# Cross-attention with a token-shift FFN on one core: the FFN one more tile behind the attention, the query projection moved by half a round, the prologue reordered

## The chip, the core and the metric

The kernel runs on one core of a Trainium2 chip. The metric is the device time of one execution in microseconds (us); several executions are summed up by their median. A core has five engines that each work through their own queue in order and wait for each other by semaphores: TensorE (PE; its weight loads are listed as PEld), VectorE (DVE), ScalarE (ACT), GpSimd (POOL) and SyncE (SP), which here issues most of the transfers.

## The reference, cut to what matters

x has 4 batches of 1024 tokens with 256 channels; the context has 154 tokens for each batch. 16 heads of 16 channels.

```python
q = layernorm_per_head(layernorm(x) @ Wq.T) * 0.5        # ln_g, ln_b
k = layernorm_per_head(context @ Wk.T)
v = context @ Wv.T
x = x + softmax(q @ k.T) @ v @ Wp.T + bp
n = layernorm(x)                                         # whole channel row
prev = n shifted by one token (zero at a batch's start)
xr, xk = mu_r * n + (1 - mu_r) * prev, mu_k * n + (1 - mu_k) * prev
x = x + sigmoid(xr @ W_r) * (square(relu(xk @ W_k)) @ W_v)
```

## The kernel before, in words

The 4096 tokens are 8 tiles of 512; two tiles share one batch's keys. The program is a prologue, `one_round(t)` for t = 0 to 7 on every engine, and an end. All orders are written out by hand: what an engine does next stands in its own `one_round`, and nothing reorders it.

The backbone of a round on TensorE is `attend(t, n)` for n = 0 to 19, which this document calls positions 0 to 19 (L385). Each writes one tile of scores of keys by queries into one of two banks of `ps_a`; ACT takes the exponential (L654) into a ring `e`. Four positions are the four heads of a group, the fifth holds the last 26 keys of all four. `weigh_values` (L407) multiplies a group's exponentials by the values, `values_transposed` (L421) turns the result, and VectorE's `divide` (L877) normalises it.

Between the positions stands the work of other tiles:
- Tile t+1, queries: `queries` (L320) projects, ACT copies and squares (`q_copy`, L609), VectorE sums the squares and finds the deviations by ten small operations on `qst` (`deviations`, L829), POOL normalises (`normalise_queries`, L1063), TensorE transposes (`q_transposed`, L326), ACT scales, VectorE and POOL split the result in a high and a low part (`q_high`, `q_low`). SP then stacks high and low parts of the queries into `xq` by 12 transfers and, each second round, those of the keys into `kb` (L230, L241).
- Tile t+1, maxima: `score_pair` (L354) computes plain scores into the two banks of `ps_b`, VectorE reduces them (`maxima`, L858), five pairs for each half `kc` of the channels; the joined maxima are transposed, copied by ACT (`maxima_copy`) and placed in `xq` by SP.
- Tile t-1, attention output and FFN: `o_transposed`, `out_projection`, then VectorE's `residual` (L900) and `x2_statistics` (L909), POOL's `rstd2` (L1114), ACT's `norm2` (L665), `x2_transposed` (L439), a copy, POOL's `differences` between neighbouring tokens (L1129), VectorE's `mix` (L919), then `ffn_keys` (L445) and `ffn_gate` (L454).
- Tile t-2: `ffn_values` (L460), VectorE's `gate_values` (L928), POOL's `output` (L1149), which also issues the store.

`ps_w` has three banks that these steps share; `reader[bank]` on TensorE holds what must have read a bank before it is written again. In the prologue `w_split` stands for the low parts of two weights, which POOL makes after `place_rest_keys(0)`; TensorE waits for it before round 0:

```python
            pool.wait_ge(columns_ready, 1)
            mask_low_keys(0)
            q_low(0)
            place_rest_keys(0)
            for n, (high, low, weight) in enumerate(((wp_high, wp_low, WP), (wv_high, wv_low, FV))):
                pool.wait_ge(w_high, n + 1)
```

## Time and profile before

| | us |
|---|---|
| median of 3 runs (lowest to highest) | 534.81 (532.08 to 535.05) |
| the profiled execution's own time | 532.85 |
| its span, first to last instruction | 531.0 |
| TensorE busy in the span | 404.1 |
| VectorE, ACT, POOL busy | 261.7, 217.9, 192.0 |

The profile is of one execution. Busy times are those of an engine's instructions; waits and the issuing of transfers do not count. The granted clock of TensorE is given as a share of its full speed. "PE <- DVE" in a wait means that the engine on the left stood idle until the one on the right was done.

### The profile page before, as it was taken

To read this page: it belongs to the slowest core of one execution; us is meant where nothing else is said; L and a number is where in the kernel's file an instruction comes from. 1 tells how busy PE (TensorE), PEld (TensorE's weight loads), DVE (VectorE), ACT (ScalarE), POOL (GpSimd) and SP (SyncE) were. 2 spreads that over 40 slices of the span, in tenths; PEclk is the share of its full clock that TensorE was granted. 3 is DMA by queue.
4 is the path that set the end of the run, shared out by engine and by line. 5 is a ranking of instruction groups with operands and counts; after the bars stand their busy time and mean duration, and the time that the engine had idled before them with its cause. 6 is when DMAs were issued, how large, how long until landed. Compare 5 with 4: busy or idle time off the path is not lost.

```text
span 531.0 us, 6072 instructions
## 1 busy us (share of the span) xinstructions
PE 404.1 (76%) x1954; PEld 249.8 (47%) x1954; DVE 261.7 (49%) x612; ACT 217.9 (41%) x399; POOL 192.0 (36%) x195
## 2 busy tenths in 40 slices
PE   3564778886899679995999499968996789579362
PEld 2341433554376336653566246743764355347332
DVE  6536535655447534862386435654565444222321
ACT  1332325454354525444545435543554243524220
POOL 7052027014234463244324543532344132314225
PEclk9977769988799969996999779978998788979868
DMA  8025006005300610036002400162015000100101
GB/s 281 0 54 137 2 1 159 3 2 131 100 2 5 156 39 2 1 102 170 1 2 82 119 0 3 48 149 75 4 39 123 0 2 0 41 1 0 41 0 40
DMA packets 19264, 28.10 MB, mean 53 GB/s; under 512 B 2848, under 2 KB 11424, under 8 KB 19232
## 3 DMA queue, kind: packets, MB, share of 16 engines
q1 hardware_dynamic: 16720, 21.68, 16.5%
q0 software_dynamic: 1152, 4.19, 2.3%
q10 hardware_dynamic: 1360, 1.84, 1.0%
q8 instruction: 16, 0.26, 0.2%
q14 instruction: 16, 0.13, 0.1%
HBM read 6.88 MB, written 4.19 MB: 21 GB/s over the span
## 4 chain that ended last, share of the span: by engine, by line
PE 55%; DVE 18%; ACT 11%; POOL 6%; issue 5%; DMA 3%; SPq 1%; POOLq 0%; ACTq 0%; DVEq 0%
PE ps_w L449 8%; PE ps_w L301 7%; PE ps_a L398 6%; PE ps_o L416 5%; PE ps_o L413 5%; PE ps_w L295 5%; DVE nmax L862 4%; PE ps_b L366 4%; PE ps_o L424 3%; ACT qn L670 3%; DMA xq<-ct 2%; DVE x1t L925 2%; PE ps_w L309 2%; DVE st L913 2%; ACT x1t L621 2%
## 5 line engine op out<-in xcount | busy, mean ns | idle before, releaser
L654 ACT ACTIVATE e<-ps_a 128x512 f32<-128x512 f32 x160 | 94.5, 594 | 178.0 <-PE ps_a L398 159.3
L862 DVE TENSOR_REDUCE nmax<-ps_b 128x4 f32<-128x512 f32 x128 | 82.2, 684 | 95.3 <-PE ps_b L366 94.6
L398 PE MATMUL ps_a<-xq,kb 98*128 98x512 f32 x128 | 69.8, 552 | 9.9 <-DMA xq<-ct 9.6
L449 PE MATMUL ps_w<-x1t,w 128*128 128x512 f32 x64 | 43.4, 818 | 25.7 <-DVE x1t L925 25.7
L424 PE MATMUL ps_o<-aux_sb,osb 128*128 128x128 f32 x128 | 23.4, 312 | 38.3 <-ACT osb L658 38.1
L1067 POOL TENSOR_TENSOR qn<-qn,qst 128x512 f32<-128x512 f32 x14 | 14.5, 1060 | 93.7 <-DVE qst L827 93.7
L398 PEld LDWEIGHTS ps_a<-xq,kb 98*128 98x128 f32 x128 | 25.8, 205 | 48.0 <-issue 43.6
L1141 POOL TENSOR_TENSOR ka<-ka 128x1024 f32<-128x1024 f32 x8 | 15.1, 1894 | 81.9 <-ACT oh L689 81.9
L366 PE MATMUL ps_b<-kmh,qh 64*128 64x512 f32 x128 | 35.0, 543 | 6.5 <-DVE nmax L862 5.5
L424 PEld LDWEIGHTS ps_o<-aux_sb,osb 128*128 128x128 f32 x128 | 16.6, 157 | 45.6 <-ACT osb L658 43.9
L413 PE MATMUL ps_o<-e,vr 128*128 128x512 f32 x64 | 36.8, 659 | 0.3 <-DVE on L881 0.3
L416 PE MATMUL ps_o<-e,vm 128*32 128x512 f32 x256 | 35.8, 633 | 0.0
L880 DVE RECIPROCAL rl<-ps_o 128x16 f32<-128x16 f32 x32 | 8.0, 251 | 53.6 <-PE ps_o L424 53.6
L449 PEld LDWEIGHTS ps_w<-x1t,w 128*128 128x128 f32 x64 | 14.9, 246 | 41.3 <-issue 41.0
L1082 POOL TENSOR_TENSOR ql<-x1t,qh 128x512 fp32r<-128x512 f32 x16 | 20.6, 1292 | 31.9 <-DVE qh L856 31.9
L301 PE MATMUL ps_w<-w,x1t 128*128 128x256 f32 x128 | 31.8, 394 | 0.0
L670 ACT ACTIVATE qn<-x,nb,rs 128x256 f32<-128x256 f32 x32 | 16.6, 589 | 35.9 <-POOL nb L1120 35.9
L301 PE MATMUL ps_w<-w,xd 128*128 128x256 f32 x128 | 30.1, 379 | 0.0
L295 PE MATMUL ps_w<-aux_sb,qn 128*128 128x128 f32 x128 | 24.5, 356 | 7.0 <-ACT qn L670 7.0
L1152 POOL TENSOR_TENSOR rt<-rt,x 128x512 f32<-128x512 f32 x16 | 20.4, 1277 | 23.8 <-DVE rt L931 23.7
L366 PEld LDWEIGHTS ps_b<-kmh,qh 64*128 64x128 f32 x128 | 13.2, 202 | 31.9 <-issue 23.2
L856 DVE CAST qh<-x1t 128x512 fp32r<-128x512 f32 x16 | 11.3, 714 | 33.2 <-ACT x1t L621 33.2
(131 smaller groups left out, 819.3 us busy)
## 6 DMA issues: line engine op xcount, KB each, us to landing
xq<-qh SPq DMA_DIRECT2D x64, 128.0 KB, 2.4
x_in<-x SPq DMA_DIRECT2D x8, 512.0 KB, 3.9
xq<-ql SPq DMA_DIRECT2D x32, 128.0 KB, 2.4
out<-rt POOLq DMA_DIRECT2D x8, 512.0 KB, 3.4
kb<-kmh SPq DMA_DIRECT2D x32, 77.0 KB, 2.1
kb<-kml SPq DMA_DIRECT2D x16, 77.0 KB, 2.1
w<-weights ACTq DMA_DIRECT2D x2, 512.0 KB, 8.7
x2t<-context SPq DMA_DIRECT2D x4, 154.0 KB, 6.9
```

The costliest lines, as they stand in the source:

```text
L295: last = pe.transpose(ps_w[:, bank, P * j:P * j + P], src[:, j, P * hf:P * hf + P], ident)
L301: last = pe.matmul(ps_w[:, bank, C * (j % 2):C * (j % 2) + C], src[:, kc, P * j:P * j + P], w[:, kc, KEPT[weight], :], start=(kc == 0), st ...
L366: pe.matmul(ps_b[:, q, :].rearrange("p (i m) -> p i m", i=4), qh[rows_, kc, P * pair:P * pair + P], kmh[rows_, buf, kc, :, 0:M0], start=Tr ...
L398: done = pe.matmul(ps_a[:, n % 2, :], kb[0:ROWS, buf, h // 2, h % 2, 0:M0], xq[0:ROWS, par, h // 2, :], start=True, stop=True)
L413: pe.matmul(ps_o[:, :], vr[:, b % 2, gr, :], e[:, (EXPS * t + 5 * gr + 4) % RING, :], start=True, stop=False, skip_group_check=True)
L416: last = pe.matmul(ps_o[SLOT * k:SLOT * k + SLOT, :], vm[:, b, 4 * gr + k, :], e[:, (EXPS * t + 5 * gr + k) % RING, :], start=False, stop= ...
L424: last = pe.transpose(ps_o[:, P * j:P * j + P], osb[:, P * j:P * j + P], ident)
L449: last = pe.matmul(ps_w[:, bank, :], w[:, kc, KEPT[FK], P * hf:P * hf + P], xk[:, kc, :], start=(kc == 0), stop=(kc == KC - 1))
L654: nc.scalar.activation(e[:, (EXPS * t + n) % RING, :], ps_a[:, n % 2, :], ACT.Exp).then_inc(e_ready, 1)
L670: last = nc.scalar.activation(xn[:, j, :], x2[:, t % 2, j, :], ACT.Identity, scale=rs[:, j:j + 1], bias=nb[:, j:j + 1])
L862: ins = dve.tensor_reduce(nmax[:, 0, pair, q, :], ps_b[:, q, :].rearrange("p (i m) -> p i m", i=4), AX_X, ALU.max, negate=True)
L1082: pool.tensor_tensor(ql[:, hf, :], qf[:, hf, :], qh[:, hf, :].bitcast(F32), ALU.subtract).then_inc(ql_ready, 1)
```

## The change

Every engine's `one_round`, the prologue and the end are written in another order. With t the round: out projection and residual stay with tile t-1; the FFN from the normalised x2 to the gate moves from tile t-1 to t-2, the values from t-2 to t-3. The query projection of a tile moves from positions 0 and 1 of the round before its own to positions 15 and 17 of the round before that. Scores for the maxima are issued unit by unit (20 for a tile) instead of pair by pair. The normalised x2 and the mixed keys get buffers of their own (`xn`; `xk` lies in `ka`), and x is loaded a second time for the residual. In the prologue queries are projected before keys, three key projections use `ps_a` and `ps_o`, two normalisations of keys move from POOL to VectorE, the constants of `kb` from POOL to ACT, and SP's stacking is ordered by four parts r, each with its own semaphore. At the end two tiles' FFN remain instead of one and a half; VectorE takes over several of POOL's steps there, and SP stores the last tile in halves.

```diff
@@ sync
             def load_x(t):
 
-                wait(sp, xb_ready, t - 1)
                 wait(sp, x1t_ready, 2 * (t - 1))
                 wait(sp, floor_ready, t - 1)
                 sp.dma_start(x_in[:, t % 2], x_rows[t]).then_inc(x_landed[t % 2], 16)
 
+            def load_residual(t):
+                wait(sp, x2_ready, 2 * t)
+                sp.dma_start(xb[:, :, :], x_rows[t]).then_inc(xb_landed, 16)
...
             def one_round(t):
-                place_maxima(t, 1)
+                if t + 3 < BLOCKS:
+                    load_x(t + 3)
                 if t % 2 == 1 and t + 1 < BLOCKS:
                     stack_keys((t + 1) // 2)
+                place_maxima(t, 1)
                 if t + 1 < BLOCKS:
                     stack_queries(t + 1)
-                if t + 2 < BLOCKS:
-                    load_x(t + 2)
+                load_residual(t)
                 if t + 1 < BLOCKS:
                     place_maxima(t + 1, 0)
-            stack_keys(0)
-            stack_queries(0)
+            load_x(2)
...
+            sp.wait_ge(masked, KC)
+            for r in range(4):
+                stack_high_keys(0, r)
+            sp.wait_ge(qh_ready, KC)
+            stack_high_queries(0, 0)
+            sp.wait_ge(low_masked, 1)
+            stack_low_keys(0, 0)
+            sp.wait_ge(ql_ready, KC)
+            stack_low_queries(0, 0)
+            stack_high_queries(0, 1)
+            stack_low_keys(0, 1)
+            stack_low_queries(0, 1)
             place_maxima(0, 0)
+            for r in (2, 3):
+                stack_high_queries(0, r)
+                stack_low_keys(0, r)
+                stack_low_queries(0, r)
             for t in range(BLOCKS):
                 one_round(t)
-            sp.wait_ge(stored, 16 * BLOCKS)
@@ tensor
+            def score_unit(t, kc, u):
...
+                wait(pe, b_read, unit(t, kc, u) - 1)
...
-                    weigh_values(t - 1, 3)
+                score_unit(t, 1, 6)
+                if p2 >= 0:
+                    x2_transposed(p2, 0, 1)
+                    x2_transposed(p2, 1, 2)
                 attend(t, 3, 3)
-                score_pair(t, 1, 3)
-                if before:
-                    ffn_values(t - 2, 0, 2)
+                score_unit(t, 1, 7)
+                if n1 < BLOCKS:
+                    q_transposed(n1, 0, 0)
+                    q_transposed(n1, 1, 1)
+                if p1 >= 0:
...
             pe.wait_ge(w_split, 2)
+
+            pe.wait_ge(kv_copied, PLACES)
...
+            ffn_keys(z - 1, 0, 0)
+            out_projection(z, 0, 1)
+            out_projection(z, 1, 2)
+            ffn_keys(z - 1, 1, 1)
+            ffn_gate(z - 1, 0, 2)
+            ffn_gate(z - 1, 1, 0)
...
@@ scalar
-                wait(act, x2t_ready, 2 * (t - 2))
-                wait(act, r_ready, 2 * (t - 2))
+                wait(act, qt_ready, 2 * t)
+                wait(act, r_ready, 2 * (t - 3))
...
+            def place_constants(n):
+
+                own = ident[ROW_MAX:ROWS, ROW_MAX:ROWS].unsqueeze(1).unsqueeze(3).broadcast_to([ROWS - ROW_MAX, G, 2, M])
+                nc.scalar.activation(kb[ROW_MAX:ROWS, n], own, ACT.Copy).then_inc(const_placed, 1)
...
@@ vector
-            def mix(t, mixed, mu, done, used):
+            def mix(t, mixed, mu, done):
                 if mixed is xk:
-                    dve.wait_ge(ql_ready, 2 * min(t + 3, BLOCKS))
-                wait(dve, used, 2 * t)
+
+                    wait(dve, kact_split, t)
...
+                if n1 < BLOCKS:
+                    maxima(n1, 1, 0, 1)
+                divide(t, 2)
+                if n2 < BLOCKS:
+                    square_sums_q(n2, 0)
+                if n1 < BLOCKS:
+                    maxima(n1, 1, 2, 3)
+                if n2 < BLOCKS:
+                    steps.then(square_sums_q(n2, 1))
+                    deviations(QCOL, QCOL + J * H, n2)
...
+            for b in (0, REST):
+                place, column = PLACE[b], QCOL + J * H + H * (PLACE[b] - PLACE[0])
+                dve.tensor_tensor(heads(kf[:, place, :]), heads(kf[:, place, :]), spread(qst[:, 2, column:column + H], H),
+                                  ALU.mult).then_inc(kn_ready, 1)
...
+                ins = dve.tensor_scalar(xn[:, j, :], x2[:, z % 2, j, :], rs[:, j:j + 1], nb[:, j:j + 1], ALU.mult, ALU.add)
+            ins.then_inc(xn2_ready, 1)
+            gate_values(z - 1, 0, 0)
+            gate_values(z - 1, 1, 1)
...
@@ gpsimd
-            def with_bias(t):
-                wait(pool, x2_ready, 2 * t)
-                pool.wait_ge(x_landed[t % 2], 16 * (t // 2 + 1))
-                pool.tensor_tensor(xb[:, :, :], x_in[:, t % 2],
+            def add_bias(t):
+                pool.wait_ge(xb_landed, 16 * (t + 1))
+                pool.tensor_tensor(xb[:, :, :], xb[:, :, :],
...
+                if p3 >= 0:
+                    output(p3, 0)
+                if p2 >= 0:
+                    differences(p2)
+                if p3 >= 0:
+                    output(p3, 1)
+                    store(p3)
+                if n1 < BLOCKS:
+                    q_low(n1)
+                if t % 2 == 1 and n1 < BLOCKS:
+                    place_rest_keys(n1 // 2)
+                if t % 2 == 0 and t + 2 < BLOCKS:
+                    mask_keys(t // 2 + 1)
+                    mask_low_keys(t // 2 + 1)
+                if p1 >= 0:
+                    rstd2(p1)
+                if p2 >= 0:
+                    kact_low(p2)
+                add_bias(t)
+                if p2 >= 0:
+                    gate(p2)
...
-            steps.then(pool.memset(kr[:, :].bitcast(F32), 0.0))
-            pool.wait_ge(aux_in, 16)
-            for n in range(2):
-                steps.then(pool.tensor_copy(
-                    kb[ROW_MAX:ROWS, n], ident[ROW_MAX:ROWS, ROW_MAX:ROWS].unsqueeze(1).unsqueeze(3).broadcast_to(
-                        [ROWS - ROW_MAX, G, 2, M])))
+            steps.then(pool.memset(kr[:, 0].bitcast(F32), 0.0))
-            normalise_keys(0)
-            normalise_keys(REST)
             pool.wait_ge(columns_ready, 1)
             mask_low_keys(0)
             q_low(0)
+            steps.then(pool.memset(kr[:, 1].bitcast(F32), 0.0))
             place_rest_keys(0)
```

TensorE in the middle of round 2, before: from the score tile at position 12 (L398; L366 are score pairs, L424 the transposes of `values_transposed`). L295 are the transposes of x2, L449 the first half of the FFN keys; both belong to tile 1.

```order
L398 MATMUL ps_a<-xq,kb 128x512
L366 MATMUL ps_b<-kmh,qh 128x512 x2
L398 MATMUL ps_a<-xq,kb 128x512
L424 MATMUL ps_o<-aux_sb,osb 128x128 x4
L295 MATMUL ps_w<-aux_sb,qn 128x128 x8
L403 MATMUL ps_a<-xq,kr 128x512 x2
L366 MATMUL ps_b<-kmh,qh 128x512 x2
L398 MATMUL ps_a<-xq,kb 128x512
L449 MATMUL ps_w<-x1t,w 128x512 x2
L398 MATMUL ps_a<-xq,kb 128x512
```

TensorE after, at the start of round 3: from position 1 (L437 are score tiles, L401 single score units, L452 and L455 a weighing). L331 with xn is the transposes of x2 of tile 1, L331 with qn those of the queries of tile 4.

```order
L437 MATMUL ps_a<-xq,kb 128x512
L401 MATMUL ps_b<-kmh,qh 128x512
L452 MATMUL ps_o<-e,vr 128x512
L455 MATMUL ps_o<-e,vm 32x512 x4
L437 MATMUL ps_a<-xq,kb 128x512
L401 MATMUL ps_b<-kmh,qh 128x512
L331 MATMUL ps_w<-aux_sb,xn 128x128 x8
L437 MATMUL ps_a<-xq,kb 128x512
L401 MATMUL ps_b<-kmh,qh 128x512
L331 MATMUL ps_w<-aux_sb,qn 128x128 x8
L463 MATMUL ps_o<-aux_sb,osb 128x128 x4
```

The x2 transposes moved from behind position 13 of the round that normalises x2 to position 2 of the next round, behind score unit 6; the FFN keys moved from position 15 to 7 and 8 of that next round.

VectorE before, at the end of a round and the start of the next: x1 statistics, then the maxima (L862) with the sums of squares of the queries (L848) and the start of the deviations.

```order
L837 BN_STATS st<-x_in 128x6 x4
L840 BN_AGGR mv<-st 128x2 x4
L843 TENSOR_SCALAR floor<-mv 128x4
L862 TENSOR_REDUCE nmax<-ps_b 128x4 x2
L848 TENSOR_REDUCE qst<-xd 128x32
L862 TENSOR_REDUCE nmax<-ps_b 128x4 x2
L848 TENSOR_REDUCE qst<-xd 128x32
L804 SCALAR_TENSOR_TENSOR qst<-qst,floor 128x64
L808 TENSOR_SCALAR qst<-qst 128x64
```

VectorE after, at the end of round 2: the second sum of squares (L940), then the whole of the deviations (L898 to L919) ahead of the reduction of score unit 4 (L956).

```order
L940 TENSOR_REDUCE qst<-xd 128x32
L898 SCALAR_TENSOR_TENSOR qst<-qst,floor 128x64
L902 TENSOR_SCALAR qst<-qst 128x64
L905 TENSOR_SCALAR qst<-qst 128x64
L910 TENSOR_TENSOR qst<-qst 128x64
L911 TENSOR_TENSOR qst<-qst 128x64
L912 SCALAR_TENSOR_TENSOR qst<-qst 128x64
L913 SCALAR_TENSOR_TENSOR qst<-qst 128x64
L917 TENSOR_TENSOR qst<-qst 128x64
L918 TENSOR_TENSOR qst<-qst 128x64
L919 SCALAR_TENSOR_TENSOR qst<-qst 128x64
L956 TENSOR_REDUCE nmax<-ps_b 128x4
```

The deviations moved from between units 5 and 6 of the next tile's second half to the end of the round before, ahead of unit 4.

SP in the prologue, before: keys, then queries (8 transfers of high parts, 4 of low ones each), then the maxima.

```order
L227 DMA x_in<-x 128x4x256
L247 DMA kb<-kmh 32x2x308 x8
L251 DMA kb<-kml 32x2x308 x4
L234 DMA xq<-qh 32x2x512 x8
L238 DMA xq<-ql 32x2x512 x4
L258 DMA xq<-ct 1x4x512 x4
```

SP after: the same transfers, by parts.

```order
L226 DMA x_in<-x 128x4x256 x2
L244 DMA kb<-kmh 32x2x308 x8
L234 DMA xq<-qh 32x2x512 x2
L248 DMA kb<-kml 32x2x308
L238 DMA xq<-ql 32x2x512
L234 DMA xq<-qh 32x2x512 x2
L248 DMA kb<-kml 32x2x308
L238 DMA xq<-ql 32x2x512
L273 DMA xq<-ct 1x4x512 x2
L234 DMA xq<-qh 32x2x512 x2
L248 DMA kb<-kml 32x2x308
L238 DMA xq<-ql 32x2x512
```

The low parts of the keys (L248), which stood 9th to 12th, are now spread; the last of them is the 25th of 26 transfers, behind the maxima (L273).

## Rows read from the trace of the kernel before

**Rows 1.** The page: busy us, share of span, instructions; clock in 40 slices.
```profile
PE 404.1 (76%) x1954; PEld 249.8 (47%) x1954; DVE 261.7 (49%) x612; ACT 217.9 (41%) x399; POOL 192.0 (36%) x195
PEclk9977769988799969996999779978998788979868
```
**Rows 2.** Windows by round: length; busy PE, PEld, DVE, ACT, POOL; clock; DMA.
```profile
0.00:55.50 55.50, 26.86 (x91) 16.63 (x91) 31.65 (x75) 14.39 (x31) 20.71 (x33) 0.85 0.40 113
55.50:98.20 42.70, 33.00 (x144) 17.55 (x144) 21.67 (x47) 19.07 (x36) 13.96 (x17) 0.83 0.21 51
98.20:154.30 56.10, 45.74 (x216) 27.66 (x216) 28.08 (x70) 26.18 (x47) 16.82 (x15) 0.88 0.23 56
...
323.60:378.80 55.20, 46.92 (x240) 29.32 (x241) 30.75 (x76) 25.97 (x47) 20.20 (x18) 0.91 0.26 66
...
434.20:484.40 50.20, 40.04 (x187) 24.08 (x188) 16.26 (x35) 20.43 (x37) 11.56 (x11) 0.83 0.03 11
484.40:531.00 46.60, 23.69 (x127) 17.12 (x125) 10.53 (x22) 8.99 (x15) 18.46 (x17) 0.81 0.07 23
```
**Rows 3.** The same view: three parts of round 5.
```profile
323.60:350.60 27.00, 26.34 (x156) 17.18 (x156) 21.29 (x59) 12.64 (x23) 8.30 (x9) 1.00 0.17 46
350.60:367.20 16.60, 9.57 (x26) 5.27 (x26) 4.70 (x9) 6.85 (x13) 6.60 (x7) 0.69 0.58 144
367.20:378.80 11.60, 11.01 (x60) 6.87 (x59) 4.76 (x10) 6.48 (x12) 5.30 (x3) 1.00 0.01 3
```
**Rows 4.** The chain that ended last, round 5: start, length, what.
```profile
348.43 1.32 DVE st L913 x4
350.74 1.04 POOL rs L1119
352.68 1.57 ACT qn L670 x3
...
356.38 1.71 PE ps_w L295 x8
...
361.00 1.53 DVE x1t L925 x2
362.67 3.07 PE ps_w L449 x4
...
369.37 1.72 PE ps_w L449 x4
```
**Rows 5.** Timeline and windows: TensorE after two waits for the maxima.
```profile
98.23 0.48 PE L398 MATMUL ps_a<-xq,kb 98*128 98x512 f32 x1 [2.21 <-DMA xq<-ct]
98.55 1.89 PE L301 MATMUL ps_w<-w,x1t 128*128 128x256 f32 x8
...
434.20 0.47 PE L398 MATMUL ps_a<-xq,kb 98*128 98x512 f32 x1 [1.49 <-DMA xq<-ct]
...
436.00:442.00 6.00, 5.53 (x14) 1.61 (x14) 1.71 (x3) 1.11 (x2) 0.00 (x0) 0.51 0.00 0
```
**Rows 6.** Groups of instructions: busy us, mean ns, then idle before and releaser.
```profile
L654 ACT ACTIVATE e<-ps_a 128x512 f32<-128x512 f32 x160 | 94.5, 594 | 178.0 <-PE ps_a L398 159.3
L862 DVE TENSOR_REDUCE nmax<-ps_b 128x4 f32<-128x512 f32 x128 | 82.2, 684 | 95.3 <-PE ps_b L366 94.6
...
L1067 POOL TENSOR_TENSOR qn<-qn,qst 128x512 f32<-128x512 f32 x14 | 14.5, 1060 | 93.7 <-DVE qst L827 93.7
...
L827 DVE SCALAR_TENSOR_TENSOR qst<-qst 128x64 f32<-128x64 f32 (+2 forms) x8 | 1.9, 235 | 0.3
```
**Rows 7.** Timeline of the prologue: start, length, engine, what, idle time before.
```profile
6.17 4.61 POOL L1200 CAST kb<-aux_sb 2x2464 fp32r<-2x2464 f32 x2
6.18 4.87 DVE L1011 SCALAR_TENSOR_TENSOR w<-wsum,w 128x256 f32<-128x256 f32 x2
...
32.88 5.23 SPq L247 DMA_DIRECT2D kb<-kmh  x8
...
42.18 0.66 POOL L1110 CAST kr<-kb 98x208 fp32r<-98x208 f32 x2 [5.82 <-DMA kb<-kml]
42.80 1.27 POOL L1214 TENSOR_TENSOR wp_low<-e,wp_high 128x512 fp32r<-128x512 f32 x1
```

More of the change, by code:

```diff
@@ L379, in maxima_transposed, with score_units @@
+            def score_units(t, kc, first, last):
+                for u in range(first, last + 1):
+                    score_unit(t, kc, u)
             def maxima_transposed(t, kc):
@@ L576, in _ @@
-            for pair in range(PAIRS):
-                score_pair(0, 0, pair)
+            keys(3, ps_o[:, :], None)
+            score_units(0, 0, 0, UNITS - 1)
             maxima_transposed(0, 0)
-            score_pair(0, 1, 0)
+            score_units(0, 1, 0, 1)
+            queries(1, 0, 0)
+            score_unit(0, 1, 2)
+            queries(1, 1, 1)
+            score_unit(0, 1, 3)
             pe.wait_ge(w_split, 2)
+            pe.wait_ge(kv_copied, PLACES)
             for t in range(BLOCKS):
@@ L1041, in _ @@
             x1_statistics(1)
-            maxima(0, 1, 0)
+            maxima(0, 1, 0, 1)
+            dve.wait_ge(kv_copied, PLACES)
+            dve.tensor_reduce(qst[:, 4, 0:QCOL].rearrange("p (b h) -> p b h", h=H),
+                              ksq_later.rearrange("p b (h d) -> p b h d", d=D), AX_X, ALU.add)
+            square_sums_q(1, 0)
+            maxima(0, 1, 2, 2)
+            dve.wait_ge(floor_ready, 2)
+            steps.then(square_sums_q(1, 1))
+            maxima(0, 1, 3, 3)
+            deviations(0, QCOL + J * H, 1)
@@ new lines, in _ @@
+            dve.wait_ge(kv2_ready, 2 * z)
+            dve.wait_ge(kact_copied, BLOCKS)
+            steps.then(dve.tensor_tensor(ka[:, :, :], ka[:, :, :], ka[:, :, :], ALU.mult))
+            dve.tensor_tensor(kal[:, :, :], ka[:, :, :], kah[:, :, :].bitcast(F32), ALU.subtract).then_inc(kact_split, 1)
+            for hf in range(2):
+                gate_values(z, hf, hf)
+                dve.wait_ge(gated, 2 * z + hf + 1)
+                dve.tensor_tensor(half_of(rt, hf), half_of(rt, hf), half_of(x2[:, z % 2], hf), ALU.add).then_inc(last_ready, 1)
@@ L1077, in q_low @@
             def q_low(t):
-                if t > 0:
-                    pool.wait_ge(stacked, 16 * 12 * t)
+                for part in stacked:
+                    wait(pool, part, 16 * 3 * t)
                 for hf in range(2):
@@ L1088, in mask_keys @@
                 wait(pool, b_ready, unit(2 * (b - 1), 0, 0))
[L1089 to L1093 removed]
+                for part in keys_stacked:
+                    wait(pool, part, 16 * 3 * (b - 1))
@@ L1099, in mask_low_keys @@
-                steps.then(pool.tensor_tensor(kl[:, :, :], kt[:, b, :, :], kh[:, :, :].bitcast(F32), ALU.subtract))
-                for j in range(2):
-                    ins = pool.tensor_tensor(kml[:, :, j, :], kl[:, :, :],
-                                             pair_mask[:, j:j + 1].unsqueeze(2).broadcast_to([P, KC, M]), ALU.mult)
-                ins.then_inc(low_masked, 1)
+                for part in keys_stacked:
+                    wait(pool, part, 16 * 3 * b)
+                first, second = (kml[:, :, j, :] for j in range(2))
@@ L1105, in place_rest_keys @@
+                masks = [pair_mask[:, j:j + 1].unsqueeze(2).broadcast_to([P, KC, M]) for j in range(2)]
+                steps.then(pool.tensor_copy(first, kt[:, b, :, :]))
+                steps.then(pool.tensor_tensor(second, kt[:, b, :, :], first.bitcast(F32), ALU.subtract))
+                steps.then(pool.tensor_tensor(first, second.bitcast(F32), masks[0], ALU.mult))
+                pool.tensor_tensor(second, second.bitcast(F32), masks[1], ALU.mult).then_inc(low_masked, 1)
             def place_rest_keys(b):
@@ L1114, in rstd2 @@
             def rstd2(t):
[L1115 removed]
+                wait(pool, xn2_ready, 2 * t)
                 pool.wait_ge(mv2_ready, t + 1)
```

695 lines of the change are left out of this document (360 added, 335 removed).

## Prediction

> **What bounds the kernel now.** I read the page first: TensorE is busy for 76% of the span, no other engine for half of it, and the clock row dips at regular distances [rows 1]. Cut by round, the span is a prologue of 55.5 us, eight rounds and an end of 46.6 us [rows 2]. A full round takes 55.2 us, holds 46.92 us of busy TensorE and has a mean clock of 0.91. Cut again, it has three parts [rows 3]: 27.0 us with TensorE busy for 26.34 at a clock of 1.00; 16.6 us with 9.57 busy at 0.69; 11.6 us with 11.01 busy at 1.00. So the loss is one stretch. Counted at full clock its work is about 9.57 x 0.69 = 6.6 us, and the whole round holds 26.3 + 6.6 + 11.0 = 43.9 us of work in 55.2.
>
> The chain through that stretch [rows 4] shows the cause. Statistics of x2, reciprocal root on POOL (1.04), normalisation on ACT (1.57), transposes on TensorE (1.71), differences on POOL, mixing on VectorE (1.53), then the FFN keys (3.07). This is one serial chain through the FFN of the tile before, started and consumed in one round. TensorE works in order and waits twice in it. After the waits its clock is at the lower of its two levels (1.2 against 2.4 GHz): the keys' first half takes 3.07 us, the second 1.72 [rows 4].
>
> **The change, part by part.**
>
> *FFN one tile further behind.* The transposes of normalised x2 move to position 2 of the next round, the FFN keys to 7 and 8, the gate to 13 and 14. From the residual at position 9 or 10 the statistics, root and normalisation now have more than half a round where they had the gap of one projection. Both waits go, with their low clock: about 55.2 - 43.9 = 11.3 us per full round.
>
> What is late next I find by walking the new order against the durations [rows 6], a 128x512 copy on ACT priced as the exponential (0.59), a reduction of a unit of scores at 0.68:
> - Score unit 6, position 2. It needs the reduction of unit 4, which VectorE now does behind the deviations of the tile after next; these start from the query copies that ACT makes after exponential 19. From the end of matmul 19: exponential 0.8 with its latency, copy and square 1.2, sum of squares 0.7, ten small operations at 0.235 and a gap each 2.9, reduction 0.7, some 0.5 of semaphores: 6.8 us. TensorE has 4.4 us to do until then (one half of FFN values, one weighing, three score tiles). Wait 2.4. Queued behind it: the x2 and q transposes, so POOL's normalisation of the queries (two of 1.06) is covered by the same wait.
> - Score unit 9 of the next tile, position 13: its reduction buffer is freed by unit 7, behind the second residual half (0.7) and the x2 statistics (1.8). Wait 1.7.
> - First unit of the second half, position 16: it needs the maxima that ACT copies after exponential 16, 0.2 + 0.59 + 0.59. Wait 1.3.
> - Second half of the query projection, position 17: its bank is freed by a tanh that stands on ACT behind that copy, two normalisations, an exponential and a copy. Wait 1.6.
>
> Together 7.0 us. A full round then is 43.9 + 7.0 = 51 us. Bounds: 44 (all waits filled by work) and 55 (waits as long as today's).
>
> *Score units one by one.* 20 single waits in place of 10 pairs. VectorE's reduction of one bank now lies beside the matmul on the other; before, the pair's two matmuls waited for both. In the full-clock part the pairs already lie beside other work [rows 3], so I count nothing there; it shortens only the prologue, where the next point binds.
>
> *Residual loaded a second time.* Eight more transfers of 512 KB on SP, one per round, behind the query stacking; the data are wanted half a round later, and SP has free time. Nothing, unless SP is late with the maxima behind it (below nothing: a free x_in buffer lets x come a round earlier, but x is not waited for in the rounds). Masking keys by halves, the shared kml buffer and the split semaphores move POOL and SP work that no row of the chain names; nothing.
>
> *Prologue.* POOL's two casts of 4.61 us in all go to ACT; beside them VectorE's first two centring operations took 4.87 [rows 7]. Queries are projected before keys, three key projections move into the wait for the deviations, and the scores start some 8 us earlier. But all this ends at one queue: SP issues its 26 transfers at 5.23 / 8 = 0.65 each [rows 7]. I let it start at 32 (before 32.88). The last low-key transfer is the 25th: 32 + 25 x 0.654 = 48.4. POOL places the rest of the keys only when it has landed, about 1.5 later as before, 0.7 for the placing, then the two weight splits of 1.27: 53.0. TensorE still waits for these before the first round. So the round starts at 53.0 where it started at 55.5; without that queue it would be near 46.
>
> *The rounds, summed.* Work of a round is busy time x clock [rows 2].
> - Round 0: 33.0 x 0.83 = 27.4, with waits of some 2 and a start at the low clock (2.7, below): 32.
> - Round 1: 45.74 x 0.88 = 40.3, less the FFN that is not yet there (keys 3.4, gate 3.5, transposes 0.9), plus waits 7.0, plus 1.4 since no FFN values cover the first wait: 41.
> - Round 2: 43.9 less the values (2.8), plus 7.0 and 1.4: 49.5.
> - Rounds 3 to 5: 3 x 51 = 153.
> - Round 6: 43.9 less the queries and x1 transposes of a tile that no longer comes (4.4), plus the first three waits 5.4: 45.
> - Round 7: 40.04 x 0.83 = 33.2, plus 4 where ACT has the last exponentials, copies and tanh one behind the other: 37.
> - End: one more tile's keys, gate, values and transposes, about 10.5 us of TensorE at full clock (the key half 1.72 in rows 4, the gate like the keys, the others an estimate from their smaller size). Before, TensorE was busy for 23.69 of 46.6 us there, so the end is between 46.6 (all in the gaps) and 57.1. The last tile's chain is broken by keys of the tile before that themselves wait for POOL's differences: I take 51.
>
> Sum: 53.0 + 32 + 41 + 49.5 + 153 + 45 + 37 + 51 = 461.5 us of span. The profiled execution took 532.85 for a span of 531.0, so add 1.85: 463.4. The median of the runs, 534.81, lies 1.96 above the profiled one: 465.3. I predict 465 us.
>
> **The rivals.**
>
> *A. Every round keeps a fall of the clock.* The trace shows both answers [rows 5]: after a wait of 2.21 us the query matmuls run at full speed (1.89 for eight), while after one of 1.49 the next 6 us have a clock of 0.51. Such a fall costs 5.53 x 0.49 = 2.7 us. With one per round in rounds 1 to 6 the time is 465 + 16 = 481, with two (after the first wait, and after the pair at 16 and 17) 497. For it: four waits in place of two, spread over the round. Against it: each is shorter than the 2.21 that did no harm, the first excepted. The Trainium skill (TensorE: Matmul & The Clock Gate, "A second HAM failure mode: psum-queue depth-cycling") says that short idle times between groups of matmuls that cycle through PSUM banks let the clock swing and cost throughput; by that rule this rival would be the forecast, and the first of the two waits [rows 5] does not agree with it.
>
> *B. The waits close.* If my chains are too long, because reductions and copies overlap better, rounds 1 to 6 lose up to 6 us each and the time is about 465 - 30 = 435. For it: ACT and VectorE are each under half busy [rows 1]. Against: each wait stands between two neighbours in the program, and no filler is placed there.
>
> *C. The gain is taken by the query path.* The queries now enter as a chain across the round's end: if copies, deviations and normalisation come 10 us later than I walk, unit 6 waits for all of it and the old round length returns: 465 + 6 x 10 = 525 to 535. For it: VectorE stands in order behind it. Against: it would take more than twice the durations of rows 6.
>
> *D. Slower: the clock stays low.* One mechanism: single score matmuls, each with a wait of its own, thin out TensorE's work so that the clock stays at the lower level for most of each round. It decides from 70 us over eight rounds, which is 17.5 us of busy time per round at half speed. If only half of a round's 44 us ran so, each would be 22 us longer: 465 + 7 x 22 = 620. Against it: 27 us in a row at 1.00 with such score matmuls among them [rows 3].
>
> **How the numbers follow.** Forecast 0.62, A 0.21, B 0.10, C 0.03, D 0.04. The forecast's own range, from the bounds of round 0 (28 to 36), of a round (48.5 to 53) and of the end (47 to 57), is 447 to 480. To leave out no more than 2 in 10 the range goes up through A and a little way into B: 440 to 497. About 1% is what a measurement of this kernel can tell from no change. Faster by more than that are forecast, A and B: 0.93; C counts as no change, 0.03; D is slower, 0.04.
>
> **What would show it.** Right: in full rounds no wait before the x2 transposes or FFN keys beyond 1 us; POOL's "nb" no longer releases ACT; full rounds of 49 to 53 us; the first round starting at 52 to 54, released by the weight split; the end near 51. The four waits should stand where I put them: the first released by VectorE's reductions behind the deviations, one by reductions behind the x2 statistics, two by ACT. Wrong: rounds above 54, a mean clock below 0.88 in full rounds (A), a first round that starts before 50, or an end above 57.

## The result and the profile after

The changed kernel takes 519.37 us (median of 4 runs, 511.36 to 523.53). The kernel before, run beside it, takes 533.67. The ratio is 0.965 with a 95% interval of 0.9596 to 0.9705: faster by 3.5%. It is that of the two fast executions, 517.85 and 511.36; the other two, 523.53 and 520.89, lie over 1.5% above the fastest and had a lower granted clock. The forecast was 465, with a range of 440 to 497. It was right that the kernel would be faster; the time lies outside the range.

The profiled execution after took 517.85 us, with a span of 516.0. First the page, to set beside [rows 1]: busy times, then the clock.

```profile
PE 430.8 (83%) x1954; PEld 259.9 (50%) x1954; DVE 302.8 (59%) x626; ACT 219.9 (43%) x399; POOL 180.0 (35%) x197
PEclk9987588999869999999899897998899899998989
```

TensorE has as many instructions as before (1954) and is busy for 430.8 us instead of 404.1. The mean clock is no lower (0.920, before 0.874), so these 27 us at least are work that as many instructions did not cost before. Now the windows by round, as in [rows 2]: length; busy TensorE, weight load, VectorE, ACT, POOL; clock; DMA.

```profile
0.00:51.86 51.86, 32.69 (x108) 19.83 (x108) 34.74 (x88) 21.15 (x37) 14.16 (x30) 0.90 0.51 142
51.86:95.47 43.61, 39.47 (x144) 20.47 (x145) 22.06 (x52) 18.41 (x34) 14.55 (x21) 0.77 0.29 74
95.47:142.04 46.57, 39.89 (x185) 22.57 (x185) 27.27 (x66) 21.65 (x41) 9.31 (x11) 0.93 0.27 66
142.04:197.58 55.54, 49.59 (x217) 28.33 (x216) 36.63 (x74) 25.15 (x47) 21.96 (x24) 0.91 0.25 62
197.58:251.75 54.17, 47.72 (x241) 29.35 (x241) 34.05 (x72) 25.71 (x48) 20.35 (x19) 1.00 0.24 64
251.75:308.78 57.03, 50.84 (x241) 31.84 (x240) 38.54 (x76) 25.68 (x48) 26.00 (x28) 0.94 0.24 61
308.78:367.39 58.61, 52.45 (x242) 31.64 (x241) 34.08 (x72) 25.72 (x48) 20.22 (x19) 0.91 0.19 49
367.39:420.89 53.50, 46.87 (x217) 27.95 (x217) 31.86 (x63) 23.92 (x45) 20.02 (x17) 0.94 0.19 51
420.89:459.00 38.11, 34.72 (x188) 21.61 (x188) 18.22 (x34) 20.89 (x39) 14.81 (x14) 1.00 0.09 29
459.00:516.00 57.00, 36.56 (x182) 26.32 (x180) 25.33 (x36) 11.57 (x20) 18.58 (x16) 0.91 0.08 28
```

| part | forecast | after | off by |
|---|---|---|---|
| prologue | 53.0 | 51.9 | -1.1 |
| round 0 | 32 | 43.6 | +11.6 |
| round 1 | 41 | 46.6 | +5.6 |
| round 2 | 49.5 | 55.5 | +6.0 |
| rounds 3 to 5 | 153 | 169.8 | +16.8 |
| round 6 | 45 | 53.5 | +8.5 |
| round 7 | 37 | 38.1 | +1.1 |
| end | 51 | 57.0 | +6.0 |

Full rounds (3 to 5) take 56.6 us on average where they took 55.9: in sum the change brought nothing there. What the kernel gained comes from the prologue (3.6), from round 1, in which no FFN stands yet (56.1 to 46.6), and from round 7 (50.2 to 38.1), where TensorE's idle time falls from 10.2 to 3.4 and the clock rises from 0.83 to 1.00, less an end that is 10.4 longer.

A full round has three terms. Work is busy time x clock: 47.7 or 47.8 in rounds 3, 4 and 5, where round 5 before had 46.92 x 0.91 = 42.7 [rows 2]. Waits are length less busy time: 6.2 to 6.5. The rest is low clock: nothing in round 3, 3.1 in round 4 and 4.7 in round 5. The waits of TensorE in these three rounds (us in total, times, longest):

```profile
PE ps_b L401 <- ACT ct L717: 4.5, 3, 1.7
PE ps_w L337 <- ACT rt L768: 4.2, 3, 1.4
PE ps_w L331 <- ACT x1t L687: 3.2, 3, 1.1
PE ps_b L406 <- DVE nmax L956: 2.1, 3, 0.7
PE ps_b L401 <- DVE nmax L956: 2.0, 3, 0.7
PE ps_w L345 <- ACT x2t L751: 1.9, 3, 0.6
PE ps_w L331 <- ACT x2t L751: 0.9, 3, 0.3
```

Before, the same rounds had two long waits, and both are gone; so are 1.9 us for the transfer of the maxima.

```profile
PE ps_o L424 <- ACT osb L658: 15.6, 6, 4.6
PE ps_w L449 <- DVE x1t L925: 8.6, 3, 3.6
```

In their place stand seven short ones, 18.8 / 3 = 6.3 us per round.

The added work shows in the timeline. In the kernel before, two score units side by side, and the eight small tiles of units 8 and 9 (start, duration, instruction):

```profile
349.72 0.50 PE L366 MATMUL ps_b<-kmh,qh 64*128 64x512 f32 x2
...
371.02 0.65 PE L373 MATMUL ps_b<-kmh,qh 64*128 64x104 f32 x8
```

Round 3 after: first two units side by side, then one alone.

```profile
216.31 0.50 PE L401 MATMUL ps_b<-kmh,qh 64*128 64x512 f32 x2
216.74 0.50 PE L437 MATMUL ps_a<-xq,kb 98*128 98x512 f32 x1
...
218.89 0.49 PE L401 MATMUL ps_b<-kmh,qh 64*128 64x512 f32 x1
219.31 0.50 PE L437 MATMUL ps_a<-xq,kb 98*128 98x512 f32 x1
```

From one start to the next, two units take 0.43 us and one alone takes 0.42. The change took apart seven of the eight pairs of big units in each round (14 x 0.21 = 2.9 us) and, at position 13, separates the small tiles of units 8 and 9: four alone take 0.65 (the first row below), where the kernel before had eight in 0.65. Together this is some 3.6 of the 5.0 us by which the work of a full round rose.

Low clock: TensorE in round 4, before and behind a wait of 0.70 us in the timeline, then windows of round 0 and of this place.

```profile
289.45 0.65 PE L406 MATMUL ps_b<-kmh,qh 64*128 64x104 f32 x4 [0.70 <-DVE nmax L956]
290.03 3.33 PE L337 MATMUL ps_w<-w,xd 128*128 128x256 f32 x8
...
293.99 1.89 PE L337 MATMUL ps_w<-w,xd 128*128 128x256 f32 x8
```

```profile
52.00:68.00 16.00, 15.26 (x44) 7.00 (x44) 8.08 (x18) 6.10 (x10) 6.37 (x7) 0.50 0.00 2
285.00:290.00 5.00, 4.30 (x28) 3.10 (x24) 4.22 (x14) 2.17 (x4) 0.96 (x3) 1.00 0.32 105
290.00:296.00 6.00, 6.00 (x21) 4.83 (x21) 5.79 (x14) 1.09 (x2) 5.84 (x5) 0.72 0.00 0
```

The two halves of the gate have eight matmuls of the same shape each: the first takes 3.33 us behind the wait, most of it at the lower level, the second 1.89 at the upper. In round 0 the clock stands at the lower level for 16 us in a row.

The prologue, to set beside [rows 7]: POOL waits for the last low-key transfer, splits the weights, and releases TensorE.

```profile
48.70 0.66 POOL L1242 CAST kr<-kb 98x208 fp32r<-98x208 f32 x2 [15.59 <-DMA kb<-kml]
...
50.54 1.26 POOL L1345 TENSOR_TENSOR wv_low<-e,wv_high 128x512 fp32r<-128x512 f32 x1
51.86 0.80 PE L437 MATMUL ps_a<-xq,kb 98*128 98x512 f32 x1 [4.34 <-POOL wv_low L1345]
```

### The profile page after: what moved, and what is told of

Its sections match the earlier page's. It is cut to its first block, busy times and chain, and to the rows that moved or that the text cites. A ratio compares the mean times of both kernels' runs of the same rounds, so it can differ in the third digit from the quotient of the medians.

```text
span 516.0 us, 6192 instructions
## 1 busy us (share of the span) xinstructions
PE 430.8 (83%) x1954; PEld 259.9 (50%) x1954; DVE 302.8 (59%) x626; ACT 219.9 (43%) x399; POOL 180.0 (35%) x197
## 4 chain that ended last, share of the span: by engine, by line
PE 60%; DVE 12%; issue 11%; ACT 7%; POOL 4%; SPq 3%; DMA 2%; ACTq 0%; DVEq 0%; POOLq 0%
PE ps_w L337 10%; PE ps_b L401 6%; PE ps_a L437 6%; PE ps_w L488 6%; PE ps_o L455 6%; PE ps_o L452 5%; PE ps_w L331 4%; PE ps_w L345 4%; PE ps_w L346 3%; PE ps_w L347 3%; PE ps_a L442 2%; DVE st L1007 2%; PE ps_o L463 2%; DVE nmax L956 1%; DVE ka L1019 1%
## 5 line engine op out<-in xcount | busy, mean ns | idle before, releaser
L956 DVE TENSOR_REDUCE nmax<-ps_b 128x4 f32<-128x512 f32 x128 | 86.7, 687 | 103.2 <-PE ps_b L401 102.5
L401 PE MATMUL ps_b<-kmh,qh 64*128 64x512 f32 x128 | 62.7, 529 | 18.6 <-ACT ct L717 11.9
L437 PE MATMUL ps_a<-xq,kb 98*128 98x512 f32 x128 | 66.7, 525 | 4.3 <-POOL wv_low L1345 4.3
L401 PEld LDWEIGHTS ps_b<-kmh,qh 64*128 64x128 f32 x128 | 23.2, 195 | 65.7 <-issue 48.2
L437 PEld LDWEIGHTS ps_a<-xq,kb 98*128 98x128 f32 x128 | 25.4, 199 | 36.4 <-issue 29.2
L488 PE MATMUL ps_w<-ka,w 128*128 128x512 f32 x64 | 33.5, 653 | 9.9 <-DVE ka L1019 9.9
L452 PE MATMUL ps_o<-e,vr 128*128 128x512 f32 x64 | 36.9, 660 | 0.0
L337 PE MATMUL ps_w<-w,xd 128*128 128x256 f32 x128 | 34.8, 423 | 2.5 <-DVE xd L1019 2.5
L455 PE MATMUL ps_o<-e,vm 128*32 128x512 f32 x256 | 36.7, 647 | 0.0
L337 PEld LDWEIGHTS ps_w<-w,x1t 128*128 128x128 f32 x128 | 26.3, 215 | 13.4 <-issue 7.9
L1279 POOL TENSOR_SCALAR rt<-rt 128x1024 f32<-128x1024 f32 x8 | 8.9, 1115 | 65.9 <-ACT rt L768 65.9
L337 PEld LDWEIGHTS ps_w<-w,xd 128*128 128x128 f32 x128 | 26.6, 212 | 8.3 <-issue 3.8
L442 PE MATMUL ps_a<-xq,kr 98*128 98x512 f32 x64 | 25.8, 485 | 0.0
L345 PE MATMUL ps_w<-wv_high,oh 128*128 128x256 f32 x64 | 21.4, 335 | 5.1 <-ACT x2t L751 3.2
L488 PEld LDWEIGHTS ps_w<-ka,w 128*128 128x128 f32 x64 | 12.4, 207 | 20.6 <-issue 20.4
```

Of the source, the lines that this page charges most:

```text
L337: last = pe.matmul(ps_w[:, bank, C * (j % 2):C * (j % 2) + C], src[:, kc, P * j:P * j + P], w[:, kc, KEPT[weight], :], start=(kc == 0), st ...
L345: pe.matmul(tile, high[:, kc, rows_], w_high[:, kc, :], start=(kc == 0), stop=False)
L401: pe.matmul(ps_b[:, q, :].rearrange("p (i m) -> p i m", i=4), qh[rows_, kc, P * (u // 2):P * (u // 2) + P], kmh[rows_, buf, kc, :, 0:M0], ...
L437: done = pe.matmul(ps_a[:, n % 2, :], kb[0:ROWS, buf, h // 2, h % 2, 0:M0], xq[0:ROWS, par, h // 2, :], start=True, stop=True)
L442: done = pe.matmul(ps_a[:, n % 2, :], kr[0:ROWS, buf, g, :], xq[0:ROWS, par, g, :], start=(g == 2 * gr), stop=(g == 2 * gr + 1))
L452: pe.matmul(ps_o[:, :], vr[:, b % 2, gr, :], e[:, (EXPS * t + 5 * gr + 4) % RING, :], start=True, stop=False, skip_group_check=True)
```

## The experiments

Theories: (1) score units one by one cost TensorE some 3.6 us of work per full round; (2) the new waits come from the order of ACT and VectorE; (3) behind waits the low clock takes more. Rivals: single tiles do no harm or help, and the rounds are paced by the other engines; a wait that is taken away comes back at the next place.

### Pairs again

```diff
-                score_unit(t, 1, 4)
...
-                score_unit(t, 1, 5)
+                score_units(t, 1, 4, 5)
```

So for every two units; and the small tiles of units 8 and 9 alternate as in the kernel before.

> The changed kernel, with TensorE's score units put back two by two: the two 64-row tiles of a pair stand next to each other again (at the position of the second), and the four small tiles of each half of the last unit alternate again. Theory 1 (a single score tile costs 0.42 us of TensorE, a pair 0.43 for both, so the change added 14 x 0.21 + 2 x 0.35 = 3.7 us of work to every full round): full rounds of 53 instead of 56.6, busy time of the big score tiles back from 7.9 to about 5 us per round, total 517 - 7 x 3.7 = about 493 (488 to 500). Rival (single tiles do no harm, since the rounds are paced by ACT and VectorE): 513 to 522. Rival (single tiles help, since a reduction lies beside each matmul): 525 and more.

Measured: 493.46 us (490.30 to 494.57), 25.9 below the changed kernel. Round 0, two full rounds and the end:

```profile
52.34:92.27 39.93, 35.69 (x145) 19.25 (x145) 20.63 (x51) 17.45 (x33) 14.52 (x21) 0.76 0.29 72
...
189.43:241.14 51.71, 45.13 (x242) 29.08 (x240) 33.46 (x71) 25.64 (x48) 20.35 (x19) 0.97 0.28 73
241.14:294.63 53.49, 46.93 (x242) 30.41 (x241) 36.23 (x75) 25.68 (x48) 25.85 (x28) 0.94 0.23 59
...
430.00:488.50 58.50, 38.01 (x182) 27.65 (x181) 25.31 (x36) 11.70 (x20) 18.68 (x16) 0.88 0.08 27
```

Work is 45.13 x 0.97 = 43.8 per full round: 3.9 of the 5.0 us are gone. Waits stay at 6.6 per round, but their list is another: 3.5 on ACT, and one of 3.0 for the reductions behind the x2 statistics, where it was 0.7. In rounds 3 to 5:

```profile
PE ps_b L411 <- DVE nmax L952: 9.0, 3, 3.0
```

Theory 1 holds; both of its rivals fall.

### What makes a pair cheap

```diff
-                buf, q = t // 2 % 2, u % 2
-                rows_ = slice(QUAD * q, QUAD * q + QUAD)
+                buf, q = t // 2 % 2, u % 2
+                half, j = u // 2 % 2, 2 * (u // 4) + u % 2
+                rows_ = slice(QUAD * half, QUAD * half + QUAD)
...
```

The matmul takes its 128 tokens by `j`, and VectorE writes the maxima to the places that belong to it.

> As the kernel with pairs, but the two tiles of a pair take the same half of the rows (heads of one half for two token tiles, in place of two halves for one token tile). Same instructions, same places, same number of weight loads. If the pair is cheap because its two tiles lie on different rows and run beside each other, it costs 0.86 here and the time is that of the changed kernel again, 513 to 523. If it is cheap because the weight load of the second is hidden behind the first, it stays at 0.43 and the time is that of the kernel with pairs, about 493.

Measured: 497.85 us (493.29 to 498.94). One pair in the kernel with pairs, and one here:

```profile
240.71 0.50 PE L401 MATMUL ps_b<-kmh,qh 64*128 64x512 f32 x2
```

```profile
240.73 0.73 PE L402 MATMUL ps_b<-kmh,qh 64*128 64x512 f32 x2
```

Neither expectation came true: the neighbourhood and the different rows each have a share. Two tiles apart take 0.84, side by side on the same half of the rows about 0.66 (0.73 less the 0.07 by which such spans overlap what follows), on different halves 0.43. So standing side by side saves about 0.2 and lying on different rows another 0.23. Of the second part 4.4 us reach the total here, where 64 pairs at 0.23 would be 14.7. A part is taken back by waits, which fall from 6.6 to 5.9 us in a full round; where the rest went was not followed, and the ranges of the two kernels (490.30 to 494.57 with pairs) overlap. The first part is as long as a weight load (195 ns in the page); whether it is that load was not tried.

### The kernel before with single units

```diff
-                score_pair(t, 1, 1)
+                score_unit(t, 1, 1, 0)
                 attend(t, 1, 1)
+                score_unit(t, 1, 1, 1)
```

> The kernel before, with each of its score pairs cut in two: the second tile comes behind the next attention score tile. Nothing else changes. Theory 1: 3.7 us more TensorE work per round, of which the part in the waiting stretch may hide: 2 to 3.7 per full round, total 534 + 14 to 26 = 548 to 560. Rival (single tiles do no harm): 530 to 538. Rival (they help): below 530.

Measured: 571.0 us (569.49 to 573.41), slower than before by 6.9%. One full round, to set beside [rows 2]:

```profile
224.12:284.96 60.84, 53.66 (x241) 31.96 (x241) 32.89 (x75) 26.08 (x47) 19.71 (x18) 0.89 0.24 60
```

The round is 5.7 us longer than before (55.18); its work rose from 42.7 to 53.66 x 0.89 = 47.8. The direction holds, and my range was too low: here all eight pairs and both sets of small tiles are cut, which is 16 x 0.21 + 2 x 0.65 = 4.7 us, not the 3.7 that I expected, and hardly any of it hid in the waits.

### The order of ACT and VectorE

```diff
@@ vector
-                    maxima(n1, 0, 3, 4)
+                    maxima(n1, 0, 3, 3)
                 if p1 >= 0:
                     residual(p1, 0, 1)
+                    residual(p1, 1, 2)
                 if n1 < BLOCKS:
-                    maxima(n1, 0, 5, 6)
+                    maxima(n1, 0, 4, 5)
                 if p1 >= 0:
-                    residual(p1, 1, 2)
                     x2_statistics(p1)
                 if n1 < BLOCKS:
-                    maxima(n1, 0, 7, 7)
+                    maxima(n1, 0, 6, 7)
@@ scalar
                     x2_copy(p2, 0, 1)
-                exponentials(t, 4, 4)
-                if p2 >= 0:
                     x2_copy(p2, 1, 2)
...
                 exponentials(t, 15, 15)
+                if p2 >= 0:
+                    ffn_tanh(p2, 0, 2)
```

On TensorE, units 8 and 9 of the next tile go behind `ffn_gate(p2, 0, 2)`. On ACT, `q_scale` goes ahead of exponential 4 too, the maxima's copy ahead of 16, the second tanh behind 16.

> The kernel with pairs, with the order of ACT and VectorE changed against the waits that the trace names: x2 statistics behind the reductions of units 4 and 5 and ahead of 6 and 7, both residual halves ahead of them, the last score unit behind the gate's first half; the copies of x2 and the scaled queries ahead of exponential 4, the tanh halves behind exponentials 15 and 16. Theory 2 (waits of 3.0 at the last unit, 1.4 at the query projection, 1.1 at the output transposes and 0.65 at the values per round, and the fall of clock behind the first): full rounds fall from 52.3 to 46 to 48, the total by 25 to 40, to 455 to 468. Rival (each wait that is taken away comes back at the next place in line): rounds 50 to 52, total 480 to 493.

Measured: 448.61 us (441.98 to 452.47), even below the range I gave. Two of the full rounds, and all the waits in rounds 3 to 5:

```profile
176.46:219.86 43.40, 43.12 (x242) 27.90 (x241) 31.49 (x71) 25.45 (x48) 20.33 (x19) 1.00 0.33 87
219.86:263.61 43.75, 43.45 (x243) 28.03 (x241) 32.92 (x75) 25.59 (x48) 25.98 (x28) 1.00 0.29 74
```

```profile
PE ps_b L401 <- DVE nmax L948: 0.8, 3, 0.3
```

The rounds now consist of TensorE's work alone. No wait came back. To see whether the two causes are separate, the order alone, with units still single:

> The changed kernel with its single score units left single, and only the order of ACT and VectorE (and the place of the last score unit) changed as in the run with pairs and order. If the cost of single tiles and the waits are two separate causes that add up: full rounds of 43.4 + 3.7 = 47, plus up to 1 for the first unit of the second half, which stands earlier; total 449 + 26 to 32 = 474 to 482. If the single tiles bring the waits and the low clock themselves: full rounds above 51, total above 495.

Measured: 474.39 us (472.21 to 475.01).

```profile
234.40:282.09 47.69, 46.72 (x241) 28.76 (x240) 33.91 (x76) 25.54 (x48) 25.96 (x28) 1.00 0.28 70
```

They add up: from 519.4, pairs alone take 25.9, the order alone 45.0, both 70.8; between the spans of the profiled executions it is 27.5, 42.9 and 70.7. The single tiles do not bring the waits or the low clock with them. Then each half of the order by itself, with pairs. VectorE's half, with the new place of units 8 and 9 on TensorE:

> The kernel with pairs, with VectorE's part of the new order alone (residual halves, reductions of 4 and 5, then the x2 statistics, then 6 and 7; last score unit behind the gate's first half). It takes away the wait of 3.0 us per round and the fall of clock behind it; the 3.5 us of waits on ACT stay. Theory 2: full rounds of 47 to 48, total 462 to 472. Rival (the waits on ACT grow by what is taken away): 480 to 493.

Measured: 461.98 us (459.16 to 464.52). One full round, and the two longest of the four waits in rounds 3 to 5:

```profile
182.75:229.72 46.97, 43.41 (x243) 27.71 (x241) 33.12 (x71) 25.64 (x48) 20.39 (x19) 1.00 0.31 80
```

```profile
PE ps_w L337 <- ACT rt L764: 4.2, 3, 1.4
PE ps_w L331 <- ACT x1t L683: 3.2, 3, 1.1
```

ACT's half:

> The kernel with pairs, with ACT's part of the new order alone (copies of x2 and scaled queries ahead of exponential 4, the tanh halves behind exponentials 15 and 16). It takes away 3.5 us of waits per round; the wait of 3.0 behind the x2 statistics and the fall of clock behind it stay. Theory 2: full rounds of 48 to 49, total 468 to 478. Rival (the long wait takes up what is gained): 485 to 493.

Measured: 476.52 us (474.00 to 478.26). One full round:

```profile
237.47:285.76 48.29, 45.01 (x242) 29.40 (x241) 35.21 (x75) 25.45 (x48) 25.97 (x28) 0.96 0.26 66
```

VectorE's half is worth 31.5 and ACT's 16.9; both together gave 44.9. The one wait of 3.0 is the dearest because the clock falls behind it: where it stays, full rounds have a clock of 0.93 to 0.97; with the 3.6 us of short waits on ACT alone the clock stays at 1.00.

### The clock in round 0

```diff
+            free(2)
+            for n in range(20):
+                pe.matmul(ps_w[:, 2, 0:C], x1t[:, n % 2, 0:P], w[:, n % 2, KEPT[WQ], :], start=True, stop=True)
             pe.wait_ge(w_split, 2)
```

> The kernel with pairs, plus 20 matmuls of 128 columns by 256 whose result nobody reads, issued in the 5.1 us in which TensorE waits before round 0. In the kernel with pairs the clock stands at 0.50 from 52 to 68 us, behind that wait. Theory 3 (idle waits lower the clock, and the low clock then costs time of its own): the clock in that stretch is 1.00 for most of it, round 0 shortens from 39.9 to 33 to 36, the total falls by 4 to 7 although work was added. Rival (round 0 is paced by VectorE, ACT and POOL, so TensorE's clock matters little there): the clock rises, round 0 stays at 39 to 40, the total within 2 of 493.

Measured: 490.45 us (489.65 to 492.01), 3.0 below the kernel with pairs. Round 0 here:

```profile
55.89:89.62 33.73, 29.73 (x147) 15.74 (x145) 18.01 (x41) 17.35 (x33) 14.00 (x21) 0.95 0.33 86
```

Round 0 falls to 33.7 us, as theory 3 says; the five runs with pairs and the prologue of the changed kernel, but without such matmuls, have 37.6 to 39.9. But the 20 matmuls, each two in the trace, took 8.90 us where 5.1 were free, so round 0 started 3.6 later. The total fell by less than the 4 to 7 that I expected, and the ranges of the two kernels overlap: a gain in the total is not shown.

### Prologue, end, and all parts

POOL's weight splits ahead of the placing of the rest keys:

> The changed kernel, with POOL's two weight splits ahead of the placing of the rest keys (which waits for a DMA for 15.6 us) instead of behind it. My theory on the prologue (the splits behind the DMA queue end it): round 0 starts at 46 to 48 instead of 51.9, and the total falls by 3 to 5 to about 514. Rival (the queue holds round 0 anyway, at its later positions): it starts earlier, is longer by as much, and the total stays at 516 to 521.

Measured: 520.78 us (518.92 to 533.00) against 519.37: no gain. The rival stands, and the run with all parts below agrees with it: round 0 starts at 49.35, 3.0 earlier than with pairs alone, but takes 42.09 instead of 39.93. The end:

```diff
-            ffn_keys(z - 1, 0, 0)
             out_projection(z, 0, 1)
             out_projection(z, 1, 2)
+            ffn_keys(z - 1, 0, 0)
```

with the x2 transposes and the differences of tile 6 put first, and all four normalisations of tile 7 on ACT.

> The kernel with pairs, with the end written in another order: the last output projection ahead of the keys of the tile before, those tile's x2 transposes and differences first, all four normalisations of the last tile on ACT. Theory (TensorE waits 4.7 us for the differences while the last projection could run, and two VectorE normalisations take 4.4 us beside POOL): the end falls from 58.5 to 50 to 53, the total by 5 to 8. Rival (the end is one serial chain of the last tile, the order before it does not matter): within 2 of 493.

Measured: 481.73 us (479.08 to 483.37), 11.7 below pairs, more than the 5 to 8 that I expected. Between the profiled executions the span falls by 7.3 and the end from 58.5 us to 50.30; the other executions had a clock of 0.925 to 0.935 here and of 0.903 to 0.916 with pairs, and why was not followed. Several things moved at once, and their shares were not separated. One piece, in the kernel with pairs, is VectorE's normalisation of two parts of 128x256 while POOL works.

```profile
455.85 1.89 POOL L1269 TENSOR_TENSOR ka<-ka 128x1024 f32<-128x1024 f32 x1
455.94 4.38 DVE L1161 TENSOR_SCALAR xn<-x,rs,nb 128x256 f32<-128x256 f32 x2 [1.48 <-POOL nb L1248]
...
457.82 2.34 POOL L1270 TENSOR_TENSOR ol<-ka,oh 128x1024 fp32r<-128x1024 f32 x1
```

In the run with the new end, ACT does four such parts:

```profile
450.11 2.06 ACT L738 ACTIVATE xn<-x,nb,rs 128x256 f32<-128x256 f32 x4
```

All parts together:

> Pairs, the order of ACT and VectorE, the end, and POOL's weight splits ahead of the rest keys, all together. If the parts add up: 30 to 45 below the kernel with pairs, 448 to 463. If waits come back elsewhere: 475 to 485.

Measured: 440.52 us (435.49 to 442.25), a ratio to before of 0.8226 (0.8172 to 0.828). Against the kernel with pairs the order gave 44.9 and the end 11.7, all parts 52.9: they add up within 4 us. My range for that, 448 to 463, was too high, since it priced the order too low. Round 0:

```profile
49.35:91.44 42.09, 35.16 (x146) 18.36 (x145) 20.92 (x54) 20.75 (x36) 15.18 (x23) 0.80 0.38 99
```

Without the move of the splits, and with 10 idle matmuls (their result is not read):

> Pairs, the order of ACT and VectorE and the new end, without the move of POOL's weight splits; and 10 idle matmuls (each shows as two of 0.22 us in the trace, 4.4 us in all) in the wait of 5.0 before round 0. Theory 3: round 0 starts at 53 to 54 and takes 33 to 35 at a clock near 1.00, where the run with all parts took 49.4 + 42.1; the total is 434 to 440. Rival (the clock in round 0 does not matter): 440 to 446.

Measured: 439.21 us (434.50 to 440.09), 0.8216 (0.8171 to 0.8261): not to be told from the run above.

```profile
53.83:90.66 36.83, 29.80 (x146) 16.70 (x145) 20.48 (x51) 17.39 (x33) 14.54 (x21) 0.95 0.37 92
```

Round 0 took 36.8, not 33 to 35. At the higher clock TensorE is busy 29.80 instead of 35.7 in the kernel with pairs, but waits 7.0 instead of 4.2: half of what the clock gives is handed to the other engines.

## Why the prediction was wrong

**The step that failed first: "the pairs already lie beside other work, so I count nothing there".** I looked for a wait in front of the pairs, found none, and took no wait for no cost. The cost was in the tiles themselves: two on different row halves take as long as one. The timeline before showed two in 0.50 us all along. Taking them apart costs 3.9 us of work per full round (47.7 against 43.8 with pairs), and half of the 54.5 by which the span was off (516.0 to 488.5 in the kernel with pairs). The Trainium skill (TensorEngine Tiling (Array Packing), "Key Properties") says that tiles of the array work independently, in parallel; the pairs at 0.43 agree, and this is the rule I should have weighed. Rival D started from the same place, but as a fall of the clock, and that was not it: with the order put right, single units run at 1.00. (The 27 us at 1.00 that I held against D contain pairs, not single units.)

The other 27 us are, by that kernel, in round 0 (39.9 for 32), in the end (58.5 for 51), and some 2 to 4 in each of rounds 1, 2 and 6 and in rounds 3 to 5 together. The forecast's own range was narrower than its bounds, too: added up over six rounds they give 442 to 487, not 447 to 480.

**Work without the FFN waits, 43.9 per round: right within about 1 us.** Both waits went, and with pairs and order full rounds take 43.4 to 43.8, just under my lower bound of 44. My 43.9 was a little high: the 0.69 by which I multiplied the middle part is a mean that also covers its idle time, and over the whole round the product is 42.7. So the kernel with the moved FFN has room for 12.3 us per round against before (11.3 forecast), once nothing takes it back. The move without the other edits was not run.

**Four new waits, 7.0 in all: the sum right by luck, the list half.** 6.3 were measured; three of my four places hold 3.6 of them. The maxima's copy was 1.5 (1.3 forecast) and the second tanh 1.4 (1.6). The reductions behind the x2 statistics were 0.7 (1.7). The wait of 2.4 at unit 6 did not come as such; 0.7 stood at unit 4, also for VectorE's reductions. I did not see three banks that ACT frees late (`x1t` 1.1, `x2t` 0.6 and 0.3).

**Low clock in round 0, 2.7: wrong.** Work was 39.47 x 0.77 = 30.4 (27.4 forecast), low clock took 9.1, waits 4.1. Single units are in that work, too: with pairs it is 35.69 x 0.76 = 27.1, as forecast. I had priced one fall as in [rows 5]; it lasted 16 us.

**Rival A was there too: the second step that failed.** The sum had no low clock in rounds 1 to 6. There busy time x (1 - clock) is 18 us, about the 16 of A's first case; with pairs it is still 16, and those rounds end 12.5 later than forecast. The falls in rounds 4 and 5 cost 3.1 and 4.7 (2.7 each was my price). The Trainium skill (TensorE: Matmul & The Clock Gate, "A second HAM failure mode: psum-queue depth-cycling") would have short idle times lower the clock. Rounds 4 and 5 (0.94 and 0.91) agree; round 3, with the same waits, and the run with VectorE's order, with 3.6 us of them per round, do not (1.00). Which wait tips it in one round and not in the next stays open.

**Prologue, 53.0: right,** for the reason given: 51.9, ended by the weight split behind the last low-key transfer.

**End, 51: too short by 6.** I had named one cause (keys that wait for POOL's differences, 4.7 us), but let the rest of the added work fall into the gaps; which part of it did not fit was tried only as a whole, in the run with the new end. VectorE's two normalisations of 2.2 each were not in the sum. VectorE's time can depend on what POOL does beside it: its first two centring operations of the weights, of the same 128x256, took 4.87 us beside POOL's casts [rows 7]; in the changed kernel, where ACT makes the casts and POOL is idle, they take 0.76.

```profile
5.80 0.76 DVE L1106 SCALAR_TENSOR_TENSOR w<-wsum,w 128x256 f32<-128x256 f32 x2
```

The Trainium skill (SBUF — State Buffer, "SBUF: two separate sides") says that VectorE and POOL share a pair of ports, which a POOL operation, or one of VectorE's in certain modes or with two inputs in SBUF, holds for a whole instruction. The centring agrees, and so do the normalisations' 4.38 us beside POOL's 1.89 and 2.34, though these were not tried without POOL.

## What to carry to other kernels

Before an instruction is moved away from its neighbour, read what the two cost together and what one costs alone; a step with no wait in front of it can still be cheap only because of where it stands. When a long chain is taken off the path, list every buffer that the moved steps hold and who frees it: the seven short waits that came here were worth more than the whole measured gain, and another order of ACT and VectorE, with one new place on TensorE, took nearly all of them away. Of several waits, remove first the one behind which the clock falls.
